# Experts gather rows by block, a group search in pairs of tiles, reordered first steps, and keys and values made in an earlier stage

### What does this kernel compute?

```python
# x, ctx: (8, 256, 256) f32: 2048 tokens of 256; every layer is x = x + f(layernorm(x))
x = x + attention(ln(x), ctx, ctx)            # l0a: 16 heads of 16, biases
x = x + moe_top1(ln(x))                       # l0f: 8 experts, 256 -> 1024 -> 256, gelu
x = x + time_warp(ctx, ln(x))                 # dtw: distances, cost recursion, path walked back
x = x + silu_gate_ffn(ln(x))                  # l1f: hidden 768
x = x + rope_attention(ln(x), ctx)            # l2a: k, v = split(ctx @ Wkv.T); rope on q and k
x = x + moe_top2(ln(x))                       # l2f: two experts for each token
x = x + top32_attention(ln(x), ctx, ctx)      # l3a: softmax over the 32 largest scores
x = x + guided_attention(ln(x))               # l3f, in which l3g finds the groups:
#   q_n = q / norm(q) per head;  sim = mean over heads of (guide_n . q_n)
#   sim = (sim - min) / (max - min);  pos = sim > 0.9;  two attentions, masked by pos and by ~pos
```

### Which lines change?

Experts: the three blocks of a stage become one. The normalised rows are stored in token order; VectorE and TensorE turn the table of slots round, so that each block has a list of the rows that it takes and of the places that its results go to; GpSimd gathers four blocks ahead and scatters each block's results; the results come back as plain loads of four tiles. The loops are written out. Alignment: keys and values of l2a are made between the recursion and the walk, and stored; l2a loads them. Group search: pairs of tiles, with the norms inside the loop. Several stages wait at first for what they need at first, and LayerNorm's first four tiles go ahead of the rest. The diff, cut:

```diff
@@ moe: rows, weights and results (GpSimd, SyncE)
-                for j in range(M):
-                    sp.dma_start(slots_x[j * 2 * P:(j + 1) * 2 * P, :].rearrange("(p r) d -> p (r d)", r=2), zero[:])\
-                        .then_inc(zeroed, 16)
...
-                        pool.indirect_dma_start(
-                            out=slots_x, out_offset=bass.IndirectOffsetOnAxis(ap=slot[:, k * NT + t:k * NT + t + 1], axis=0),
-                            in_=xn[:, t, :], in_offset=None).then_inc(scattered.sem, 16)
...
+            for g in range(4):
+                sp.wait_ge(x_norm, 4 * (g + 1))
+                sp.dma_start(rows_x[4 * g * P:4 * (g + 1) * P, :].rearrange("(t p) d -> p t d", p=P), xn[:, 4 * g:4 * g + 4, :])\
+                    .then_inc(kept, 16)
...
+            def gather(j):
+                if j >= 4:
+                    pool.wait_ge(b_turned, j - 3)
+                pool.indirect_dma_start(out=xs[:, j % 4, :], out_offset=None, in_=rows_x,
+                                        in_offset=bass.IndirectOffsetOnAxis(ap=take[:, j:j + 1], axis=0))\
+                    .then_inc(rows_in[j % 4].sem, 16)
+
+            def scatter(j):
+                pool.wait_ge(y_done, j + 1)
+                pool.indirect_dma_start(out=rows_y, out_offset=bass.IndirectOffsetOnAxis(ap=put[:, j:j + 1], axis=0),
+                                        in_=y[:, j % 2, :], in_offset=None).then_inc(rows_out[j % 2].sem, 16)
+
+            pool.wait_ge(widx_set, 1)
+            fetch(0, 0)
+            fetch(1, 0)
+            fetch(0, 1)
+            fetch(1, 1)
+            pool.wait_ge(kept, 64)
+            pool.wait_ge(put_set, 1)
+            for j in range(4):
+                gather(j)
+            for j in range(NB):
+                if j + 2 < NB:
+                    fetch(0, j + 2)
+                if j:
+                    scatter(j - 1)
+                    if j + 1 < NB:
+                        fetch(1, j + 1)
+                if j + 4 < NB:
+                    gather(j + 4)
+            scatter(NB - 1)
@@ moe: the turned table (VectorE, then TensorE)
+            for n in range(0, KT, CUT):
+                nc.vector.tensor_tensor(at_r[:, n:n + CUT, :], c["iota"][:, 0:P].unsqueeze(1).to_broadcast([P, CUT, P]),
+                                        rank[:, n:n + CUT].unsqueeze(2).to_broadcast([P, CUT, P]), ALU.is_equal).then_inc(at_set, 1)
+            dve.wait_ge(turned, 1)
...
+                mm = nc.tensor.matmul(invs, at_r[:, n, :], at_b[:, n, :, :].rearrange("p w b -> p (w b)"),
+                                      start=(n == 0), stop=(n == KT - 1))
@@ moe: the way back
-                        pool.indirect_dma_start(out=yb[:, n, :], out_offset=None, in_=slots_y,
-                                                in_offset=bass.IndirectOffsetOnAxis(ap=slot[:, n:n + 1], axis=0))\
-                            .then_inc(back[t].sem, 16)
+                    sp.dma_start(yb[:, n:n + 4, :], rows_y[P + n * P:P + (n + 4) * P, :].rearrange("(t p) d -> p t d", p=P))\
+                        .then_inc(back[t // 4], 16)
@@ alignment (TensorE, between the recursion and the walk)
             pe.wait_ge(passed, SLOTS - LAG)
+            pe.wait_ge(kv_w_in, 32)
+            pe.wait_ge(dd_done, B)
+            for i, b in enumerate(KV_ORDER):
+                if i >= 4:
+                    pe.wait_ge(a_again[i - 4], 16)
+                if i >= 2:
+                    pe.wait_ge(kv_ev, 2 * (i - 1))
+                for o in range(DC):
+                    for c in range(DC):
+                        mm = nc.tensor.matmul(psD[i % 2][:, o, :], kv_sb[0][:, c, o * P:o * P + P], aT[:, b % 4, c, :],
+                                              start=(c == 0), stop=(c == DC - 1))
+                mm.then_inc(kv_ps, 1)
+                for t in range(QT):
+                    for c in range(DC):
+                        mm = nc.tensor.matmul(psB[i % 2][:, t * D:t * D + D], aT[:, b % 4, c, t * P:t * P + P], kv_sb[1][:, c, :],
+                                              start=(c == 0), stop=(c == DC - 1))
+                mm.then_inc(kv_ps, 1)
+            pe.wait_ge(kv_ev, 2 * B)
             pe.wait_ge(row_set, 1)
@@ paired_attention (SyncE; l2a makes no keys and values)
+                if kv_at is not None:
+                    if b >= 2:
+                        sp.wait_ge(k2_set, b - 1)
+                        sp.wait_ge(v_ev, b - 1)
+                    of = kv_at[b].rearrange("p (w c n) -> p w c n", w=2, c=DC)
+                    sp.dma_start(kf[:, b % 2, :, :], of[:, 0]).then_inc(kv_in[b % 2], 16)
+                    sp.dma_start(vraw[:, b % 2, :, :], of[:, 1]).then_inc(kv_in[b % 2], 16)
+                    return
@@ find_groups (TensorE, ScalarE, VectorE)
-            with pe.Fori(1, NT // 2) as i:
-                for k in range(2):
-                    tile(i * 2 + k, k, True)
+            for b in range(B):
+                if b + 1 < B:
+                    turn(b + 1)
+                queries(b)
...
+            for b in range(B):
+                if b + 2 < B:
+                    normalise(b + 2)
+                if b + 1 < B:
+                    read_t(b + 1)
+                square(b)
+                if b:
+                    lengths(b - 1)
+            lengths(B - 1)
...
+            for b in range(B):
+                sums(b)
+                if b:
+                    cosines(b - 1)
+            cosines(B - 1)
@@ picked_attention (VectorE; one of the reordered beginnings)
             stats.moments(dve, 0)
             offsets(0)
-            stats.moments(dve, 1)
-            offsets(1)
-            nc.vector.memset(vp[:, 1, :, :, :].rearrange("p k c m -> p (k c m)"), 0.0).then_inc(vp_zero, 1)
-            dve.wait_ge(w_in, 16 * n_w)
+            dve.wait_ge(k_in, 64)
...
             read_mask(0)
+            stats.moments(dve, 1)
+            offsets(1)
+            nc.vector.memset(vp[:, 1, :, :, :].rearrange("p k c m -> p (k c m)"), 0.0).then_inc(vp_zero[1], 1)
```

More of the change, by code:

```diff
@@ L154, in picked_attention @@
         first_k, first_v = psO[1], psX
-        w_in, bias_set, off_set, x_norm, vp_zero, m_cap = (
-            s.sem(n) for n in ("w_in", "bias_set", "off_set", "x_norm", "vp_zero", "m_cap"))
+        k_in, q_in, w_in, bias_set, off_set, x_norm, m_cap = (
+            s.sem(n) for n in ("k_in", "q_in", "w_in", "bias_set", "off_set", "x_norm", "m_cap"))
+        vp_zero = [s.sem(f"vp_zero{p}") for p in range(2)]
         kv_in, m_in = ([s.sem(f"{n}{p}") for p in range(2)] for n in ("kv_in", "m_in"))
@@ L666, in paired_attention @@
         most = {"pv": 2 * B, "s1": 4 * NQ, "s2": 4 * NQ}
-        turns = [(what, i) for what, i in turns if 0 <= i < most.get(what, B)]
+        turns = [(what, i) for what, i in turns if 0 <= i < most.get(what, B) and (kv_at is None or what not in ("k", "v"))]
         turn_of = {use: i for i, use in enumerate(turns)}
@@ L724, in _ @@
             for y in range(2 * B):
-                if ctxT is not None and y % 2 == 0 and y // 2 + 4 < B:
+                if given and y % 2 == 0 and y // 2 + 4 < B:
                     load(y // 2 + 4)
@@ L752, in projected @@
                 out = take(what, b)
-                if what == "q" or ctxT is None:
+                if what == "q" or not given:
                     pe.wait_ge(xT_ev, b + 1)
@@ L855, in register_fold @@
                 mm.then_inc(rg_sum_ps, 1)
+            x_turned(0)
+            for what, there, n in (("q", q_in, n_q), ("k", k_in, 1), ("v", v_in, 1)):
+                if kv_at is not None and what != "q":
+                    continue
+                pe.wait_ge(there, 16 * n)
+                projected(0, what)
+            x_turned(1)
             pe.wait_ge(w_in, 16 * n_w)
@@ L980, in _ @@
             k_parted(0)
+            pool.wait_ge(w_in, 16 * n_w)
+            add_bias(0)
+            add_bias(1)
             for n in range(LAST):
@@ L1067, in _ @@
                     exponents(z)
-                if t == 1 and b + 1 < B:
+                if t == 1 and b + 1 < B and kv_at is None:
                     read_k(b + 1)
@@ L1099, in exchange @@
             def exchange(b, i, f, read, shuffled, sin_done, turn_done):
-                dve.wait_ge(read, b + 1)
+                if read is None:
+                    dve.wait_ge(kv_in[b % 2], 32 * (b // 2 + 1))
+                else:
+                    dve.wait_ge(read, b + 1)
                 if b >= 2:
@@ L1671, in _ @@
                         nc.vector.scalar_tensor_tensor(out=x[:, t, :], in0=yb[:, k * NT + t, :], scalar=gate[:, k, t:t + 1],
                                                        in1=x[:, t, :], op0=ALU.mult, op1=ALU.add).then_inc(added, 1)
-        for t in range(NT):
-            dma["back"][t].base += 16 * k_top
+    for p in range(2):
+        for counted in (w1_in, w2_in, rows_out):
+            counted[p].base += 16 * ((NB + 1 - p) // 2)
+    for p in range(4):
+        rows_in[p].base += 16 * ((NB + 3 - p) // 4)
```

(129 more changed lines are left out.)

842 lines of the change are left out of this document (395 added, 447 removed).

### What did one profiled run look like?

One profiled execution on the slowest core, in us unless ns is written; L12 is line 12 of the kernel. 1 busy time (PEld: TensorE's weight loads), 2 busy tenths in 40 slices (PEclk: granted clock), 3 DMA queues, 4 the chain that ended last, 5 costly groups with the idle time before them and its releaser, 6 DMA issues. The chain is left out here.

```text
span 2811.3 us, 41872 instructions
## 1 busy us (share of the span) xinstructions
PE 2037.6 (72%) x13025; PEld 1632.3 (58%) x13025; DVE 1657.5 (59%) x5348; ACT 1097.2 (39%) x3087; POOL 1003.1 (36%) x1053
## 2 busy tenths in 40 slices
PE   6983788499159869834989907777777777763995
PEld 4653788399138756534888805555555555542663
DVE  5763000388962258640101138999999999935773
ACT  3551222355021125411322206666666666610443
POOL 3312222400000056224222245666666666504440
PEclk9995899755569979957999956676667666556997
DMA  2112554410000011124354230000000000000112
GB/s 84 63 62 74 210 181 171 127 28 1 0 34 1 12 34 62 63 101 166 112 175 139 94 97 8 8 9 8 1 8 8 1 1 1 1 6 23 36 46 72
DMA packets 99753, 163.61 MB, mean 58 GB/s; under 512 B 19774, under 2 KB 78038, under 8 KB 91606
## 3 DMA queue, kind: packets, MB, share of 16 engines
q1 hardware_dynamic: 77112, 79.62, 8.9%
q0 software_dynamic: 22464, 81.83, 8.3%
HBM read 191.23 MB, written 39.35 MB: 82 GB/s over the span
## 5 line engine op out<-in xcount | busy, mean ns | idle before, releaser
L546 DVE MATCH_REPLACE8 l3a_left<-l3a_top,l3a_left 128x256 f32<-128x256 f32 x768 | 310.0, 413 | 0.0
L539 DVE MAX8 l3a_top<-l3a_left 128x8 f32<-128x256 f32 x768 | 287.1, 417 | 0.0
L357 POOL TENSOR_TENSOR l3a_prob<-l3a_expd,l3a_rest 128x512 f32<-128x512 f32 x128 | 162.5, 1269 | 230.6 <-ACT l3a_rest L437 230.5
L264 PE MATMUL l3a_psT<-all_ident,l3a_prob 128*128 128x128 f32 x512 | 124.0, 388 | 162.2 <-POOL l3a_prob L357 162.2
L282 PE MATMUL l3a_psO<-l3a_probT,l3a_vp 128*128 128x128 f32 x1024 | 214.5, 375 | 28.8 <-ACT l3a_probT L453 28.8
L282 PEld LDWEIGHTS l3a_psO<-l3a_probT,l3a_vp 128*128 128x128 f32 x1024 | 184.1, 269 | 81.2 <-ACT l3a_probT L453 47.9
L264 PEld LDWEIGHTS l3a_psT<-all_ident,l3a_prob 128*128 128x128 f32 x512 | 83.8, 197 | 185.6 <-POOL l3a_prob L357 185.2
L344 POOL TENSOR_TENSOR l3a_kept<-l3a_raw_sc,l3a_mone 128x512 f32<-128x512 f32 x128 | 163.0, 1274 | 57.7 <-ACT l3a_raw_sc L421 57.1
L1602 ACT ACTIVATE l2f_ffn_hT<-l2f_ffn_psH,l2f_ffn_wt 128x128 f32<-128x128 f32 x312 | 89.0, 368 | 229.7 <-PE l2f_ffn_psH L1557 190.4
L1557 PE MATMUL l2f_ffn_psH<-l2f_ffn_xsT,l2f_ffn_wt 128*128 128x128 f32 x1248 | 154.0, 284 | 29.6 <-DMA l2f_ffn_wt<-in_L_table,l2f_ffn_idx 28.2
L437 ACT ACTIVATE l3a_rest<-l3a_left,l3a_nmax 128x256 f32<-128x256 f32 x256 | 116.1, 502 | 150.6 <-DVE l3a_left L546 149.8
(11 more groups left out here) (492 smaller groups left out, 4749.5 us busy)
## 6 DMA issues: line engine op xcount, KB each, us to landing
l2f_ffn_xs<-slots_x SPq DMA_DIRECT2D x39, 128.0 KB
slots_y<-l2f_ffn_y SPq DMA_DIRECT2D x39, 128.0 KB
slots_x<-l2f_route_zero SPq DMA_DIRECT2D x19, 256.0 KB, 3.0
o_at<-l0a_oraw SPq DMA_DIRECT2D x16, 256.0 KB, 2.0
l0a_osum<-o_at SPq DMA_DIRECT2D x32, 128.0 KB
o_at<-l2a_oraw SPq DMA_DIRECT2D x16, 256.0 KB, 2.0
l2a_osum<-o_at SPq DMA_DIRECT2D x32, 128.0 KB
o_at<-l3f_oraw SPq DMA_DIRECT2D x16, 256.0 KB, 2.0
```

The costliest lines, as they stand in the source:

```text
L264: mm = nc.tensor.transpose(psT[u % 2][:, kc, e, :], prob[:, u % 4, e, kc * P:kc * P + P], ident[:])
L357: nc.gpsimd.tensor_tensor(prob[:, u % 4, :, :], expd[:, u % 2, :, :], rest[:, u % 2, :, :], ALU.subtract).then_inc(picked, 1)
L539: ins = nc.vector.max(top[:, e, eight], rows[:, e, :] if r else scores[:, e, :])
L546: ins = nc.vector.match_replace(out=rows[:, e, :], in_to_replace=top[:, e, eight], in_values=rows[:, e, :] if r else scores[:, e, :], imm_ ...
```

### How fast was the old version?

| what | value |
|---|---|
| time, median of 3 runs | 2816.24 us (2799.23 to 2816.45) |
| the profiled execution, and its span | 2813.1 us, 2811.3 us |
| TensorE, busy | 2037.6 us (72%) |
| VectorE, busy | 1657.5 us (59%) |
| ScalarE, busy | 1097.2 us (39%) |
| GpSimd, busy | 1003.1 us (36%) |
| moved by DMA, mean rate | 163.61 MB, 58 GB/s |
| mean granted TensorE clock | 0.767 |

### Faster or slower?

The changed kernel takes 2588.79 us (median of 4 runs, 2584.24 to 2591.72), the kernel before 2816.34 us beside it.

The account below looks back on a forecast made before the run. The kernel was taken as a chain of stages, each ending before the next begins, so gains add stage by stage: 38 + 27 + 25 + 38 + 12 = 140 us less, so 2676 us, range 2625 to 2735.

Parts of the forecast that it names:

- the expert block loops: Block loops of both expert stages: no gain in the sum, met only as a risk of weights delayed 3 us a block.
- The path to slower that the prediction named: All 62 expert blocks: gathers and scatters on GpSimd's queue delay weights 3 us each, losing 186 us; about 2862 us.
- Experts' entry: Start of both expert stages: TensorE's waits for rows, 55.3 and 31.0 us, fall to 28 and 20; 38 us less.
- Experts' return: End of both expert stages: contiguous four-tile loads halve VectorE's 35.6 us wait, half that again in the first; 27 us less.
- Group search: Serial loop of 16 tiles, 89.9 us to its extremes; eight pairs with norms inside take near 52; 38 us less.
- Keys and values: Made in TensorE's 60.3 us idle in alignment, free; 29 us of TensorE work leaves the second attention, 25 us less.
- Earlier first steps and fewer block boundaries: Earlier first steps, and two block boundaries fewer in each expert stage: perhaps 12 us less.

### Why was the prediction wrong?

The direction was right, and the size was not: the kernel is 227.6 us faster, where 140 were forecast and 191 was the most that the range held.

**The step that failed: the expert block loops were put at no change.** The sum took these loops as they were and met them only as a risk, without a reason for the nothing; this is the main cause of the miss. Of the 221.4 us by which the profiled span is shorter, 70.6 lie in them. In the kernel before, TensorE stood idle there for 56.8 us, nearly all of it in 28 waits for first-layer weights (26.6 us in the first stage, 28.2 in the second), and its matmuls took 15.9 us longer for the same number. GpSimd issued the first-layer weights of a block behind the second-layer weights of the block before it, which are needed later and waited for VectorE. In a block with a new expert the weights went out 4.1 us before TensorE was ready for them, and its matmuls began 7.6 us after the issue. The change puts the fetch ahead: in the block looked at, it went out 8.79 us before the matmul. With this order put into the kernel before, the loops went from 205.1 and 323.5 us to 175.7 and 291.3, and the kernel took 2746.98 us, at a ratio of 0.9774. With the old order alone put into the changed kernel, they were back at 204.6 and 323.0 us, and the kernel took 2658.53 us. For written-out loops, indices without copies and the rows on GpSimd's queue together that leaves 9.0 us by the first run and 1.0 us by the second.

**The path to slower that the prediction named** was that rows and results on GpSimd's queue would delay the weights by 3 us a block. That did not happen: in the changed kernel they are on that queue, and TensorE's idle time in the two loops is 1.09 and 1.06 us. The prediction asked what the added transfers would do to the queue, and not in which order the diff issues what was in it already. The idle time stood on the page before, named as waits on weights.

**Without the loops** the kernel would be 150.8 us faster by these profiles, close to the 140 forecast. That is luck: the experts' entry and return gave 25.8 us more than their terms, and the second attention 25.4 us less than its own.

**Experts' entry, forecast 38 us less.** It is 48.7 us: 64.5 to 51.3 us in the first stage and 89.8 to 54.3 in the second. The mechanism held, and its size was off: TensorE's wait for the first rows fell from 86.3 us in both stages to 14.3, where 48 were to stay. The stretch fell by 23.3 us less than the wait; what took these was not isolated.

**Experts' return, forecast 27 us less.** It is 42.1 us: 26.7 to 14.3 and 53.0 to 23.3. The mechanism held here too. The forecast halved VectorE's wait for the results; the wait fell to a quarter, from 35.6 to 8.1 us in the second stage and from 17.6 to 6.6 in the first, and that is 38.5 of the 42.1 us.

**Group search, forecast 38 us less.** GpSimd's wait for the smallest and largest cosine went from 89.9 to 47.6 us, 42.3 less, as reasoned. TensorE was busy 16.65 of 20 us before, at a granted clock of 0.50, with VectorE at 4.96 and ScalarE at 2.68. Now it is busy 16.23 of 20 at a clock of 0.81, and VectorE and ScalarE work beside it for 15.27 and 14.40:

```profile
2300.00:2320.00 20.00, 16.23 (x78) 13.87 (x79) 15.27 (x48) 14.40 (x32) 0.00 (x0) 0.81 0.00 0
```

No run put this part back alone.

**Keys and values, forecast free in the alignment and worth 25 us in the second attention.** The first half held: TensorE's wait before the alignment's path is walked fell from 60.3 to 30.3 us, and the stage stayed at 306.4. The second half failed. The step that failed was to read 29.19 busy us of 30 as TensorE being the limit of the second attention. Its busy time there fell from 177.33 to 154.72 us, and the stage took 226.9 us, where it had taken 226.5; with the keys and values put back into it, and all else as changed, it took 220.6. With the move TensorE is busy 25.34 of 30 us and VectorE 25.51:

```profile
1020.00:1050.00 30.00, 25.34 (x324) 17.62 (x320) 25.51 (x40) 15.47 (x32) 14.64 (x17) 1.00 0.25 84
```

Neither is full. The time that the move freed became waits of TensorE, against the run with keys and values put back: for VectorE's maxima of the scores 22.4 us instead of 8.9, for GpSimd's turned keys 20.3 instead of 15.3, and for an addition on VectorE 6.0, where no such wait was listed. VectorE had read the values from PSUM in 417 ns a copy; with the move it copies them from SBUF in 1246 ns (medians). With these copies on ScalarE (436 ns) the wait of 6.0 us goes and the stage takes 222.4 us, so they account for 4.5 of the 6.3 us that the move costs. What sets the length of the stage instead was not isolated; the hand-over of score banks between TensorE and VectorE is the candidate, argued from the waits and not shown.

**Earlier first steps and fewer block boundaries, forecast 12 us.** The stages where little else changed are 5.5 us (the gated layer) and 6.1 us (the top-32 attention) shorter, and the second attention, with its own keys and values, 5.9 us (226.5 to 220.6). That is 17.5 us, of which the move above took 6.3 back. The boundaries fell in the entry and the return, and none of this was tried one by one.

### What carries over to other kernels?

When one engine issues transfers for several consumers in turn, list for each fetch when its buffer comes free, what it stands behind, and when it is needed: a fetch that is due early must not stand behind one that waits for something late. An engine's wait on a transfer on the page before is a term of the sum, and the first question to a diff that touches that queue is whether its order changes. A busy share near full is no proof that work taken off that engine shortens the stage (here 29.19 of 30 us, and nothing gained); look for what the engine will wait for when the work is gone.

### What did the runs show of the hardware?

A stall can cost twice. In the kernel before, TensorE waited 3.47 us for weights ahead of 1440.50, and the next 32 first-layer records took 5.46 us, where the following 32 took 3.73. TensorE's rows of the timeline:

```profile
1440.50 5.46 PE L1557 MATMUL l2f_ffn_psH<-l2f_ffn_xsT,l2f_ffn_wt 128*128 128x128 f32 x32 [3.47 <-DMA l2f_ffn_wt<-in_L_table,l2f_ffn_idx]
...
1449.47 3.73 PE L1557 MATMUL l2f_ffn_psH<-l2f_ffn_xsT,l2f_ffn_wt 128*128 128x128 f32 x32
```

and the stretches of the stall and of the matmuls behind it:

```profile
1437.00:1440.50 3.50, 0.03 (x2) 0.01 (x1) 0.42 (x1) 0.00 (x0) 1.72 (x4) 1.00 0.94 340
1440.50:1446.00 5.50, 5.50 (x34) 5.50 (x35) 0.00 (x0) 1.14 (x5) 0.69 (x1) 0.69 0.66 210
```

The granted clock fell from 1.00 (2.4 GHz) to a mean of 0.69 after the stall, so part of that stretch ran at the lower level of 1.2 GHz. This did not follow every stall. Of the 28 waits for weights in the two expert loops, six were followed by 5.40 to 5.46 us for the next 32 records; behind the first of each stage, during which the granted clock was at 0.50 already, they took 5.86 and 5.98 us; behind the other 20 the 32 records took 3.81 to 3.84 us. The length of the wait alone does not tell them apart: 2.02 us was followed by the slow stretch, 2.46 us was not. The six make some 10 of the 15.9 us by which TensorE's busy time in the loops was longer than in the changed kernel, by an estimate of 1.7 us each. The Trainium skill (TensorE: Matmul & The Clock Gate, "HAM oscillation — how this bites in real kernels") describes waits for transfers after which the next tile starts at the lower clock; the trace agrees in those six cases, 5.46 us against 3.73 in the one shown.

VectorE's copies out of SBUF ran into GpSimd's work. Here are two of them, in the second attention of the changed kernel, beside GpSimd's turning of the keys (rope):

```profile
1033.68 1.26 POOL L945 TENSOR_TENSOR l2a_kf<-l2a_kf,l2a_cosT 128x512 f32<-128x512 f32 x1
1033.96 2.40 DVE L1133 COPY l2a_vd<-l2a_vraw 128x256 f32<-128x256 f32 x2
...
1034.90 1.31 POOL L948 TENSOR_TENSOR l2a_turned<-l2a_turned,l2a_sinT 128x512 f32<-128x512 f32 x1
...
1036.36 1.27 POOL L952 TENSOR_TENSOR l2a_kf<-l2a_kf,l2a_turned 128x512 f32<-128x512 f32 x1
```

The pair took 2.40 us and ended at 1036.36, 0.15 us after GpSimd's second operation (1034.90 + 1.31 = 1036.21) and as its third began; seven of the eight pairs end so. The eighth, beside two TENSOR_SCALAR operations of GpSimd, took 0.92 us, and the shortest single copy 295 ns. The Trainium skill (SBUF — State Buffer, "SBUF: two separate sides") says that VectorE, in a two-port mode such as it gives for fp32 copies within SBUF, and GpSimd share a port pair that one holds for a whole instruction while the other blocks, and that ScalarE waits for neither. The trace agrees in the seven pairs, with a median copy of 1246 ns on VectorE and 436 on ScalarE; no run moved GpSimd's operations away to test it.
